# A decoder layer on eight cores: TensorE adds x to the output product, the weighted sum goes by batch halves, and V is moved in pairs of tiles

**Profiler page.** How to read it: one execution, slowest core, us unless ns; L and a number is a source line. 1 busy time by engine, 2 the same in 40 slices (tenths; PEclk the granted TensorE clock), 3 DMA queues, 4 the chain that set the end, 5 groups by cost and what they waited for, 6 DMA issues and landing times.

```text
span 54.6 us, 1480 instructions; the slowest of 8 cores (53.0 to 54.6 us)
## 1 busy us (share of the span) xinstructions
PE 45.7 (84%) x571; PEld 32.7 (60%) x571; DVE 34.5 (63%) x117; ACT 26.8 (49%) x75; POOL 22.2 (41%) x53
## 2 busy tenths in 40 slices
PE   2994499799999994999807999999999999999900
PEld 1670389678787882776507819876439664755600
DVE  2431753569953998175700663999985599899820
ACT  0730102686799889618540308940406239594200
POOL 6980699200000029890800040028254426997400
PEclk9999999999999999855555559999999999999999
DMA  0374003802001010119500000000000000003021
GB/s 0 96 177 115 1 10 67 239 9 47 18 14 27 2 34 20 33 13 289 153 9 0 0 0 0 6 0 12 0 0 0 0 0 0 0 0 96 0 63 33
DMA packets 5248, 2.16 MB, mean 40 GB/s; under 512 B 2137, under 2 KB 5242, under 8 KB 5242
## 3 DMA queue, kind: packets, MB, share of 16 engines
q1 hardware_dynamic: 4954, 1.81, 13.1%
q10 hardware_dynamic: 288, 0.26, 2.0%
HBM read 1.51 MB, written 0.26 MB: 32 GB/s over the span
## 4 chain that ended last, share of the span: by engine, by line
PE 42%; DMA 17%; SPq 15%; DVE 13%; ACT 4%; issue 3%; ACTq 1%; DVEq 0%
PE ps L1014 13%; SPq L178 10%; DMA V<-Vn 10%; DMA X<-in_x_dram 8%; PE ps L901 4%; PE ps L1013 3%; PE ps L904 3%; DVE EL L444 2%; PE ps L920 2%; DVE mx L440 2%; PE ps L999 2%; PE ps L1006 2%; PE ps L912 2%; PE ps L991 2%; SPq L213 1%
## 5 line engine op out<-in xcount | busy, mean ns | idle before, releaser
L303 POOL TENSOR_TENSOR rstd<-mv,half 128x1 f32<-128x1 f32 x12 | 6.9, 582 | 15.3 <-DVE mv L410 15.2
L901 PE MATMUL ps<-still 128*128 128x256 f16 x47 | 8.7, 338 | 1.1 <-DVE still L400 1.1
L1014 PE MATMUL ps<-ew_sb,x3T 128*128 128x512 f32 x16 | 8.2, 592 | 0.0
L901 PEld LDWEIGHTS ps<-still 128*128 128x128 f16 x47 | 5.4, 121 | 2.9 <-DVE still L400 1.1
L440 DVE TENSOR_REDUCE mx<-ps 128x8 f32<-128x512 f32 x8 | 5.3, 684 | 1.2 <-PE ps L941 1.2
L776 ACT ACTIVATE late<-ps,mask 128x128 f32<-128x128 f32 x15 | 4.3, 378 | 1.9 <-DVE mask L483 1.0
L761 ACT ACTIVATE EH<-ps 128x512 f16<-128x512 f32 x8 | 4.7, 613 | 0.1
L757 ACT ACTIVATE ET<-ps 128x512 f32<-128x512 f32 x8 | 4.7, 612 | 0.1
L170 POOL TENSOR_SCALAR eb_above<-eb_sb,lower_sb 24x128 bf16<-24x128 f32 x1 | 0.6, 600 | 10.2 <-DMA eb_sb<-in_L_ffn_expert_b_dram 10.2
L754 ACT ACTIVATE mT<-ps 128x128 f16<-128x128 f32 x8 | 2.1, 277 | 5.1 <-PE ps L963 5.0
L490 DVE SCALAR_TENSOR_TENSOR mine<-ps,mask,mine 128x128 f32<-128x128 f32 x13 | 4.4, 345 | 0.3
(11 more groups left out here) (102 smaller groups left out, 105.9 us busy)
## 6 DMA issues: line engine op xcount, KB each, us to landing
ew_sb<-in_L_ffn_expert_W_dram SPq DMA_DIRECT2D x1, 512.0 KB, 5.0
V<-Vn SPq DMA_DIRECT2D x16, 18.0 KB, 2.2
X<-in_x_dram SPq DMA_DIRECT2D x4, 64.0 KB, 3.5
C<-in_ctx_dram SPq DMA_DIRECT2D x1, 256.0 KB, 3.1
out_dram<-O SPq DMA_DIRECT2D x4, 64.0 KB, 1.6
w_sb<-in_L_attn_w_qkv_dram ACTq DMA_DIRECT2D x1, 192.0 KB, 4.3
late_sb<-in_late_dram SPq DMA_DIRECT2D x1, 68.0 KB, 2.8
ident<-in_early_dram ACTq DMA_DIRECT2D x1, 64.0 KB, 2.2
```

The lines of the kernel that those rows point to most:

```text
L303: g.tensor_tensor(rstd[:, n - 1, t, :], mv[:, n - 1, t, 1:2], half[:, :], ALU.pow).then_inc(S[f"root{n}"], 1)
L901: mm(ps[:, 0:WARM_COLS], still[:, 0:P], still[:, :], start=True, stop=True)
L1014: mm(y, x3T[:, t, :], ew_sb[:, es, :].rearrange("p e n -> p (e n)"), start=False, stop=True).then_inc(S[f"experts{half}"], 1)
```

**Starting point.**

| | before |
|---|---|
| time, median of 3 runs | 56.65 us (56.34 to 56.70) |
| the profiled execution: its own time | 56.42 us |
| its span, slowest core (all cores 53.0 to 54.6) | 54.6 us |
| TensorE busy | 45.7 us, 84% |
| VectorE busy | 34.5 us, 63% |
| ScalarE busy | 26.8 us, 49% |
| GpSimd busy | 22.2 us, 41% |
| zero matmuls | 47 instructions, 8.7 us |
| mean granted TensorE clock, that core | 0.906 |

**Reference program.**

```python
def attn(x):                        # 16 heads of depth 8, batches of 64 tokens
    q, k, v = split(x @ w_qkv + b_qkv)      # rope depends on the head, not the token
    p = softmax(rope(q) @ rope(k).T / sqrt(8))
    return (p @ v) @ w_fc + b_fc
def xattn(q, c):                    # a decayed running sum of c * c, gated by q
    r[t] = 0.9 * r[t - 1] + c[t] * c[t]
    return q * r
def ffn(h):                         # 8 experts, the best one for each token
    sel = argmax(relu(h @ W1 + b1) @ W2 + b2)
    return h @ expert_W[sel] + expert_b[sel]
x = x + attn(layernorm(x))
x = x + xattn(layernorm(x), ctx)
x = x + ffn(layernorm(x))           # x: 64 x 64 x 128, float32
```

**Modification.** x is added by a third matmul of `project_out`, identity times X, into the same PSUM bank; the tile x1 is gone, and VectorE reads x1 from PSUM in `stats`, `gate` and `add2`. The weighted sum runs per batch half, with 64 columns of the weights and 18 of V where it had 128 and 36, so it has twice as many matmuls (192 instead of 96), and the division takes one instruction instead of two. V is moved for two tiles at a time, 8 transfers instead of 16, all ahead of the load of the expert weights. The order of all engines and the PSUM banks are set anew, and there are 37 zero matmuls instead of 47. The core of the diff; the rest of it is order and bank numbers:

```diff
-            def move_v(t, b, h):
-
-                sp.dma_start(V[T * h:T * h + T, t, h, b, :, :].rearrange("p c r -> p (c r)"),
-                             Vn[T * b:T * b + T, t, h, :, :].rearrange("p c r -> p (c r)")).then_inc(v_in[t], 16)
+            def move_v(pair, b, h):
+
+                two = slice(2 * pair, 2 * pair + 2)
+                sp.dma_start(V[T * h:T * h + T, two, h, b, :, :].rearrange("p t c r -> p t (c r)"),
+                             Vn[T * b:T * b + T, two, h, :, :].rearrange("p t c r -> p t (c r)")).then_inc(v_in[pair], 16)
...
+            sp.wait_ge(S["b_lowest"], 1)
+            sp.dma_start(b_rows[0:BPARTS, 0:2 * P], b_low[:, 0:CUT_QK]).then_inc(b_row_in, 16)
+            sp.dma_start(b_rows[0:BPARTS, 2 * P:], b_low[:, CUT_QK:]).then_inc(b_row_in, 16)
+            sp.wait_ge(S["lo_v"], 2)
+            move_v(0, 0, 0)
+            move_v(0, 0, 1)
+            sp.wait_ge(S["eb_lowest"], 1)
+            sp.dma_start(eb_all[0:BPARTS, :], eb_rows[:, :]).then_inc(eb_row_in, 16)
+            move_v(0, 1, 0)
             sp.wait_ge(S["ffn_room"], 1)
             sp.dma_start(w1_sb[:, 0:HIDDEN], w1).then_inc(ffn_in, 16)
-            sp.wait_ge(S["b_lowest"], 1)
-            sp.dma_start(b_rows[0:BPARTS, 2 * P:], b_low[:, CUT_QK:]).then_inc(b_row_in, 16)
-            sp.dma_start(b_rows[0:BPARTS, 0:2 * P], b_low[:, 0:CUT_QK]).then_inc(b_row_in, 16)
-            sp.wait_ge(S["lo_v"], 1)
+            sp.dma_start(b1_sb[0:HIDDEN, :], column(b1)).then_inc(ffn_in, 16)
             move_v(0, 1, 1)
-            move_v(0, 0, 0)
-            move_v(0, 0, 1)
-            move_v(0, 1, 0)
-            sp.dma_start(b1_sb[0:HIDDEN, :], column(b1)).then_inc(ffn_in, 16)
-            sp.wait_ge(S["lo_v"], 2)
-            move_v(1, 1, 1)
+            sp.wait_ge(S["lo_v"], 4)
             move_v(1, 0, 0)
             move_v(1, 0, 1)
+            move_v(1, 1, 0)
+            move_v(1, 1, 1)
+            sp.dma_start(ew_sb[:, :, :], ew.rearrange("e k n -> k e n")).then_inc(ew_in, 16)
             sp.dma_start(w2_sb[0:HIDDEN, :], w2).then_inc(ffn_in, 16)
             sp.dma_start(w2_sb[HIDDEN:HIDDEN + 1, :], row(b2)).then_inc(ffn_in, 16)
-            sp.dma_start(eb_sb[:, :], eb.unsqueeze(0).to_broadcast([BPARTS, EXPERTS, P])).then_inc(eb_in, 16)
-            sp.wait_ge(S["lo_v"], 3)
-            move_v(2, 0, 0)
-            move_v(2, 0, 1)
-            sp.wait_ge(S["lo_v"], 4)
-            move_v(3, 0, 1)
-            move_v(2, 1, 1)
-            move_v(3, 1, 1)
-            sp.dma_start(ew_sb[:, :, :], ew.rearrange("e k n -> k e n")).then_inc(ew_in, 16)
-            move_v(3, 0, 0)
-            move_v(1, 1, 0)
-            move_v(2, 1, 0)
-            move_v(3, 1, 0)
-            sp.wait_ge(S["eb_lowest"], 1)
-            sp.dma_start(eb_all[0:BPARTS, :], eb_rows[:, :]).then_inc(eb_row_in, 16)
...
-                src = (X, x1, x2)[n - 1]
-                v.bn_stats(st[:, n - 1, t, 0:6], src[:, t, :]).then_inc(S[f"stats{n}"], 1)
+                src = (X[:, t, :], x1(t), x2[:, t, :])[n - 1]
+                v.bn_stats(st[:, n - 1, t, 0:6], src).then_inc(S[f"stats{n}"], 1)
...
+            def got(t):
+                return bank("c", t)[:, 0:2 * RUN].rearrange("p (h f) -> p h f", f=FCOL)
+
             def invert(t):
-                got = bank("c", t)[:, 0:4 * RUN].rearrange("p (g h b f) -> p b g h f", h=2, b=2, f=FCOL)
-                v.reciprocal(rec[:, t, :].rearrange("p (g h) -> p g h", h=2), got[:, 0, :, :, DEPTH]).then_inc(S["invert"], 1)
+                v.reciprocal(rec[:, t, :], got(t)[:, :, DEPTH]).then_inc(S["invert"], 1)
 
             def divide(t):
-                for b, name in enumerate(("divide_a", "divide_b")):
-                    rows = slice(T * b, T * b + T)
-                    got = bank("c", t)[rows, 0:4 * RUN].rearrange("p (g h b f) -> p b g h f", h=2, b=2, f=FCOL)[:, b]
-                    over = rec[rows, t, :].rearrange("p (g h) -> p g h", h=2)
-                    v.tensor_tensor(att[rows, t, :].rearrange("p (g h f) -> p g h f", h=2, f=DEPTH),
-                                    got[:, :, :, 0:DEPTH], over.unsqueeze(3).to_broadcast([T, PAIRS, 2, DEPTH]),
-                                    ALU.mult).then_inc(S[name], 1)
-
-            def add1(t):
-                v.tensor_tensor(x1[:, t, :], bank("c", t)[:, 0:P], X[:, t, :], ALU.add).then_inc(S["add1"], 1)
+                v.tensor_tensor(att[:, t, :].rearrange("p (h f) -> p h f", f=DEPTH), got(t)[:, :, 0:DEPTH],
+                                rec[:, t, :].unsqueeze(2).to_broadcast([P, HEADS, DEPTH]), ALU.mult).then_inc(S["divide"], 1)
 
             def gate(t):
-                v.scalar_tensor_tensor(out=gated[:, t, :], in0=x1[:, t, :], scalar=mv[:, 1, t, 0:1],
+                v.scalar_tensor_tensor(out=gated[:, t, :], in0=x1(t), scalar=mv[:, 1, t, 0:1],
                                        in1=rs[:, t, :], op0=ALU.subtract, op1=ALU.mult).then_inc(S["gate"], 1)
 
             def add2(t):
                 v.scalar_tensor_tensor(out=x2[:, t, :], in0=gated[:, t, :], scalar=rstd[:, 1, t, :],
-                                       in1=x1[:, t, :], op0=ALU.mult, op1=ALU.add).then_inc(S["add2"], 1)
+                                       in1=x1(t), op0=ALU.mult, op1=ALU.add).then_inc(S["add2"], 1)
...
-            def weigh(t):
+            def weigh_part(t, E, part, first, last):
                 for p in range(PAIRS):
                     g, jj = divmod(p, HALVES)
-                    cols = bank("c", t)[:, 4 * FCOL * p:4 * FCOL * p + 4 * FCOL]
-                    for part in range(2):
-                        mm(cols, EH[:, t, jj, g, :], V[:, t, :, :, part, FCOL * p:FCOL * p + FCOL],
-                           start=(p == 0 and part == 0), stop=False, skip_group_check=True)
+                    for b in range(2):
+                        tok = slice(T * b, T * b + T)
+                        done = mm(bank("c", t)[tok, 2 * FCOL * p:2 * FCOL * p + 2 * FCOL], E[:, t, jj, g, tok],
+                                  V[:, t, :, b, part, FCOL * p:FCOL * p + FCOL], start=(p == 0 and first), stop=last,
+                                  skip_group_check=True)
+                return done
+
+            def weigh(t):
+                weigh_part(t, EH, 0, True, False)
+                weigh_part(t, EH, 1, False, False)
 
             def weigh_low(t):
-                for p in range(PAIRS):
-                    g, jj = divmod(p, HALVES)
-                    cols = bank("c", t)[:, 4 * FCOL * p:4 * FCOL * p + 4 * FCOL]
-                    last = mm(cols, EL[:, t, jj, g, :], V[:, t, :, :, 0, FCOL * p:FCOL * p + FCOL],
-                              start=False, stop=True, skip_group_check=True)
-                last.then_inc(S["weigh_low"], 1)
+                weigh_part(t, EL, 0, False, True).then_inc(S["weigh_low"], 1)
 
             def turn_att(t):
                 nc.tensor.transpose(bank("c", t)[:, 3 * P:4 * P], att[:, t, :], ident[:, :]).then_inc(S["turn_att"], 1)
 
             def project_out(t):
                 mm(bank("c", t)[:, 0:P], attT[:, t, :], wfc[:, :], start=True, stop=False)
-                mm(bank("c", t)[:, 0:P], ones_rows[:, :], b_rows[:, 2 * P:3 * P], start=False,
-                   stop=True).then_inc(S["project_out"], 1)
+                mm(bank("c", t)[:, 0:P], ones_rows[:, :], b_rows[:, 2 * P:3 * P], start=False, stop=False)
+                mm(bank("c", t)[:, 0:P], ident[:, :], X[:, t, :], start=False, stop=True).then_inc(S["project_out"], 1)
...
-            warm(banks[7], 5)
+            warm(banks[1], 2)
+            pe.wait_ge(S["high1"], 4)
+            weigh(3)
+            warm(banks[6], 2)
+            pe.wait_ge(S["divide"], 3)
+            turn_att(2)
             pe.wait_ge(S["copy_attT"], 2)
             project_out(1)
-            pe.wait_ge(S["divide_b"], 3)
-            turn_att(2)
-            pe.wait_ge(v_in[3], 64)
-            pe.wait_ge(S["high1"], 4)
-            weigh(3)
-            warm(banks[3], 2)
+            pe.wait_ge(S["low1"], 1)
+            weigh_low(3)
+            pe.wait_ge(S["norm3"], 1)
+            turn_x3(0)
             pe.wait_ge(S["copy_attT"], 3)
             project_out(2)
-            warm(banks[3], 2)
-            pe.wait_ge(S["low1"], 1)
-            weigh_low(3)
-            warm(banks[3], 6)
-            pe.wait_ge(S["norm3"], 1)
-            turn_x3(0)
-            warm(banks[0], 2)
-            pe.wait_ge(S["divide_b"], 4)
-            turn_att(3)
+            pe.wait_ge(eb_row_in, 16)
             pe.wait_ge(ew_in, 16)
-            pe.wait_ge(eb_row_in, 16)
             pe.wait_ge(S["copy_x3T"], 1)
             experts(0, 0)
```

More of the change, by code:

```diff
@@ L43 @@
 BANKS = {
[L44 to L54, removed]
+    "rs": (2,),
+    "xq": (0, 1, 4, 5),
+    "k": (2, 3, 7, 0),
+    "s0": (6, 0, 4, 1),
+    "s1": (7, 2, 1, 5),
+    "e0": (6, 2, 6, 0),
+    "e1": (1, 3, 0, 4),
+    "c": (7, 3, 2, 1),
+    "d": (6, 0, 4, 6),
+    "y0": (5, 1, 7, 5),
+    "y1": (7, 3, 2, 0),
 }
```

(366 more changed lines are left out.)

101 lines of the change are left out of this document (28 added, 73 removed).

**Estimate beforehand.** TensorE was taken to bound the kernel where the change acts. Wait for V -1.95, clock -1.0, VectorE's addition -0.3, halved sum +1.3 and TensorE's addition of x +0.4 gave -1.55 us: 55.1 us, range 53.3 to 57.2.

**Outcome.** Faster: a run takes 6.9% less time than it did.

The kernel after takes 52.75 us, median of 4 runs (52.26 to 53.62), against 56.50 us before on the same chip: a ratio of 0.931 (95% interval 0.922 to 0.939), 3.75 us less. Some executions of any kernel here run some per cent longer than its others, and as the ratios leave these out, they can differ a little from the quotient of the medians. The profiled execution took 53.62 us; its slowest core, core 5, spans 51.8 us at a mean granted clock of 0.960, the other seven 46.8 to 50.9 us.

What follows compares the result with a forecast made beforehand.

Steps and rivals of the forecast that it cites:

- the 1.95 us: TensorE's stand from 27.06 to 29.01 us on tile 1's product, waiting for V; predicted to go entirely, -1.95 us.
- the one long hole ahead of the experts: TensorE, almost never idle from 6 us on, was said to have one long hole there: the wait for V, 1.95 us.
- The clock: Granted clock 0.50 in the wait for V, 1.00 only at 33 us; part of the work sped up, -1.0 us.
- the halved sum: Weighted sum on TensorE: 96 more matmuls, 3.9 us in all at 41 ns each, counted as +1.3 us on the path.
- the addition of x: Addition by TensorE, two instructions a tile, 0.22 us for two on the chain; counted as +0.4 us on the path.
- VectorE's: VectorE's addition of x, 0.28 us a tile, leaves the path: -0.3 us on the chain.
- assumption on overlap: Weighted sum's two halves write different output halves, so they partly overlap and partly fall into slack: 1.3 of 3.9 us.
- worst case: Smaller matmuls overlap with nothing, clock stays low: 59.2 us, near 57.5 us if half hides; slower had chance 0.20.

**Why the prediction was wrong: one hole of two was seen, and the clock behind them was priced too low.**

The prediction was 55.1 us with a range of 53.3 to 57.2 us; the kernel took 52.75 us. The direction was right, the gain was 3.75 us where 1.55 us was forecast.

**The main cause.** Two edits of the sync engine's queue make the whole gain. Put into the kernel before and nothing else, they bring it from 56.57 us on that chip to 50.71 us (ratio 0.901, interval 0.890 to 0.912). They are V moved in pairs of tiles ahead of the expert weights, and the expert biases loaded before the output weights. They take away two holes in TensorE's work at 19 to 29 us, and with them the fall of the granted clock from 1.00 to 0.50: from 14 to 35 us its mean is 0.67 to 0.84 on the cores before, and 1.00 on all eight with the two edits. The rest of the change gives 2.0 us of this back.

**"V of tiles 0 and 1 should then land well before 27 us, so the 1.95 us go": right.** With V moved in pairs and nothing else changed no core waits for V, and the kernel took 54.40 us against 56.57.

**The step that failed: "the one long hole ahead of the experts is the wait for V".** There was a hole before it, on every core, and on cores 3 and 5 it was the only one of the two. GpSimd stood over 10 us before the load of the expert biases, which the sync engine had issued behind moves of V, and the low part of the exponentials came after them in GpSimd's fixed order. TensorE waited for it for 0.7 to 2.7 us, and on seven of eight cores ran at half clock from there on; only core 4, with 0.7 us, held 1.00 until the wait for V. The trace had it: TensorE busy for only 1.07 us from 20 to 22 us on the slowest core, and a wait of GpSimd for the biases of 10.2 us on the page of its profile. The prediction showed the first of these for the clock and did not read the hole in it. It also looked only at the slowest core, where that hole was 0.9 us, near the shortest of the eight, and it passed over the move of the bias load in the queue. The page "TensorE: Matmul & The Clock Gate" of the Trainium skill says, in the section "Architectural detail: the array is 16× 32×32, not 1× 128×128", that GpSimd works strictly first in, first out, per core of its own. The trace agrees: on core 3 the low part starts at 20.81 us, right behind the first split of the biases at 20.24 us.

**The clock: right in kind, too small.** The prediction put 1.0 us on work that would run at full clock again, and took the wait for V as the only hole. But on the slowest core the clock had fallen some 4 us before that wait began at 27.06 us. Its stretches, columns time, PE, PEld, DVE, ACT, POOL, clock, DMA share, GB/s:

```profile
22.00:24.00 2.00, 2.00 (x46) 1.55 (x47) 0.79 (x3) 0.78 (x3) 1.82 (x4) 0.66 0.08 19
24.00:26.00 2.00, 1.96 (x41) 1.50 (x42) 1.37 (x4) 1.36 (x3) 0.58 (x1) 0.50 0.82 218
```

Ten zero matmuls in the first hole, with V in pairs, kept the clock at 1.00 on all cores of the profiled execution and took the kernel from 54.40 to 51.92 us though the low part came as late as ever: 2.5 us by the clock alone. The bias load moved forward in their place gives 50.71 us, which leaves 1.2 us for the wait. The same page of the Trainium skill, in "Part 1: The HAM clock gate", says that the low clock is the resting state and that activity releases it. The traces agree in part: 1.00 on all cores where the hole was filled, 0.50 behind the open hole on six of eight cores, while two stayed at 1.00.

**Why the two edits need each other.** The biases loaded early and nothing else changed gave 57.24 us, ratio 1.005. TensorE reached the wait for V sooner and stood there for 2.9 to 5.5 us, and the clock fell there. With V in pairs alone the first hole was left, 1.0 to 1.4 us long, and six of eight cores still fell to 0.50. With neither hole the clock stayed at 1.00 there on all cores, and the gains of 0 and 2.2 us make 5.9 us together. A sum of single terms, as the prediction made it, cannot give that.

**The arithmetic: its cost came near by luck, and in the new order it is nothing.** The prediction took 1.3 us for the halved sum and 0.4 us for the addition of x, less 0.3 us for VectorE's, which no run measured by itself. It started from 41 ns for a full-width matmul, read behind the wait for V, where the granted clock was 0.50; at 1.00 sixteen of them take 0.40 us, 25 ns each. From 41 ns it came to 3.9 us for 96 more of them and put it down to 1.3 us by an assumption on overlap. (Its worst case halves by this to 57.25 us, not 57.5.) Half-width matmuls run at 19 ns each, so a tile pays 0.37 us for the sum, 1.5 us for four: near the 1.3 us, not by the way it was reached. The addition of x was read as 0.22 us a tile, and half of it was counted; it costs 0.28 us a tile, 1.1 us for four, not 0.4. In the order of before with both queue edits the fastest cores take 2.3 us longer by this (49.0 against 46.7 us), though as a time of the kernel it is not settled, since its executions spread from 51.75 to 61.89 us. In the order of after it costs nothing that can be measured: with the old arithmetic put back there the kernel took 52.88 us against 52.75. So the new order with the old arithmetic is 2.2 us behind the two queue edits alone, and has room for the new arithmetic. The page "TensorEngine Tiling (Array Packing)" of the Trainium skill, "Theoretical Speedup", gives up to 2x where one dimension is 64 or less. Measured here is 1.3x in time per matmul, which does not make up for twice as many.

**What the order costs, in part.** The kernel after keeps one zero matmul of five behind the first turn of x and asks for the second turn before the first projection. On its core 1, where x came late, TensorE stood 1.8 us before the first turn and 0.7 us before the second, and the clock fell. From TensorE's timeline:

```profile
6.01 0.30 PE L887 MATMUL ps<-ident,xn 128*128 128x128 f32 x1 [1.75 <-DVE xn L405]
6.14 0.27 PE L880 MATMUL ps<-still 128*128 128x256 f16 x1
7.13 0.47 PE L887 MATMUL ps<-ident,xn 128*128 128x128 f32 x1 [0.71 <-DVE xn L405]
```

Its stretches, same columns as above:

```profile
7.00:8.00 1.00, 0.87 (x3) 0.79 (x4) 0.64 (x6) 0.27 (x1) 0.59 (x2) 0.56 0.03 8
8.00:9.00 1.00, 1.00 (x6) 0.79 (x5) 0.68 (x2) 0.08 (x1) 0.95 (x4) 0.50 0.16 41
```

It reached the scores 7.4 us after the first turn of x, core 0, at 1.00 throughout, 5.7 us after it. The spans fit this. The fastest core, where x came early, is as fast in the kernel after as with the two queue edits alone, 46.8 us in both. Cores whose first turn began at 5.7 us or later span 50.2 to 51.8 us in the kernel after and 48.3 to 48.7 us with the queue edits alone. So the 2.0 us lie on the cores where x comes late, the slowest among them. No run put the start of the order back alone, so that it is the cause was read from the traces and not shown. Nor was the pairing of V's moves tried apart from their place ahead of the expert weights, or either queue edit undone in the kernel after.

**What to carry to other kernels.**

Look for every hole of the busiest engine on every core, not for the longest on the slowest, and follow each to its root: an in-order engine that waits for a load it needs late also holds back what stands behind it in its order. Price a hole with the low clock that follows it, and price two holes together, since one left over takes back what the other gave. Once V no longer held TensorE up, moving one load of 12 KB forward in the queue took the kernel from 54.40 to 50.71 us, more than all the arithmetic that the change is named for.

**What the runs showed that was not expected.**

- A hole of 1.0 to 1.4 us was followed by the half clock on six of eight cores of the same execution and by none on two. Those two spanned 47.9 and 48.2 us, the six 50.5 to 52.3 us, with the same program.
- Ten matmuls on zeros, 1.26 us of work that computes nothing, took 2.5 us off the kernel.
- The change as made leaves 2.0 us behind: its two queue edits alone give 50.71 us.
- The record of the granted clock can be wrong for a stretch. In the kernel after, core 7 shows 1.00 from 7 to 9 us, while a pair of 128x256 matmuls took 1.06 us there, as on core 1 at 0.50; on core 0 at 1.00 the same pair took 0.60 us. So a clock in a row is best checked against the duration of a known matmul.
